# Expert rows summed in DRAM, and query products spread over the attention prologue

### Which function is being tuned?

```python
# x: (1, 2048, 256); ctx_1024: (1, 1601, 256); 16 heads of 16
x = _layernorm(x + L0_attn(x))
x = _layernorm(x + L0_xattn(x, ctx_1024, mask))     # keys where mask == 0 are left out
x = _layernorm(x + L0_ffn(x))
x = _layernorm(x + L1_attn(x))
x = _layernorm(x + L1_xattn(ctx_1024, x))           # all 1601 keys
x = _layernorm(x + L1_ffn(x))

def L1_ffn(x, w_router, w_gate, w_up, w_down):      # 8 experts, 704 hidden
    topw, topi = top_k(softmax(x @ w_router.T), 2)
    topw = topw / sum(topw)
    h = silu(x @ w_gate[e].T) * (x @ w_up[e].T)     # of each expert e
    return sum over the two chosen e of topw[e] * (h @ w_down[e].T)
```

### What does the change do?

Attention: only the first chunk's queries are made ahead of the items. The other six query products stand between items on TensorE, the first difference of each chunk between items on VectorE, and the second one goes to GpSimd. SyncE loads half of the keys, stores and loads the first queries, and brings the context and the other half of the keys behind them. Value tiles come at the end of the first pass.

Experts: a row carries four more words (token number, lesser weight, gap of the weights, best expert). VectorE weighs each tile's rows as it copies them, and GpSimd adds them by an indirect DMA with `compute_op=ALU.add` to `sums`, which begins as a copy of x. Behind the last add four plain loads bring `sums` back. `rows_out`, its clearing and the gathers go; `rows_in` is cleared later in the program.

```diff
+            Q_PRODUCT_AT = {n * (1 if window else 3): (1 + n // 2, n % 2) for n in range(6)}
+            Q_REST_AT = {2: 1, 4: 2, 6: 3} if window else {6: 1, 12: 2, 18: 3}
+            VALUES_FROM = 7 if window else 19
...
+                early_keys[a].all_stored(eng)
+                load_keys(0)
+                all_free(eng)
+                for i in range(4):
+                    eng.dma_start(Qst[96:97, i, :, :].rearrange("o h t -> o (h t)"),
+                                  io["ones"][0:1, :]).then_inc(const_rows.sem, 16)
+                store_parts(0, 0)
+                stored[0].wait(eng, 48)
+                load_q(eng, 0, 0, 0)
+                load_q(eng, 1, 1, 0)
+                store_parts(0, 1)
                 ctx_free(eng)
                 eng.dma_start(ctx_w, io["ctxT"][:, :, bass.ds(start, keys)]).then_inc(ld_ctx.sem, 16)
+                stored[0].wait(eng, 96)
+                load_q(eng, 2, 2, 0)
+                for m in range(2):
+                    store_parts(1, m)
+                load_keys(1)
+                for c in range(2, NC):
...
             @part("pe")
             def _(eng):
                 banks_free(eng)
                 eng.wait_ge(ld_w, 16 * (1 + HG))
-                for c in range(NC):
-                    ready(eng, c)
-                    for m in range(2):
-                        if c >= 2:
-                            q_rest1.wait(eng, c - 2, m + 1)
-                        product(eng, ps[:, 4 + 2 * (c % 2) + m, :], wq, m, X, c).then_inc(q_mm.sem, 1)
+                for m in range(2):
+                    q_product(eng, 0, m)
...
             @part("dve")
             def _(eng):
-                for c in range(NC):
...
+                q_rest(eng, 0)
+                q_third(eng, 0)
...
             @part("pool")
...
+                for c in range(1, NC):
+                    q_third(eng, c)
...
                         first_pass(i, n, s, s, s < 2)
                         s += 1
+                        if i == 0 and n in Q_PRODUCT_AT:
+                            q_product(eng, *Q_PRODUCT_AT[n])
...
                         item(i, n, s, s)
                         s += 1
+                        if i == 0 and n in Q_REST_AT:
+                            q_rest(eng, Q_REST_AT[n])
...
-                eng.dma_start(rows_out[bass.ds(j * P, P), :], y[:, u, :]).then_inc(y_stored[u], 16)
...
+            eng.wait_ge(added, final * 16 + 16)
+            for i in range(4):
+                eng.dma_start(acc[:, 4 * i:4 * i + 4, 0:D],
+                              sums[4 * i * P:(4 * i + 4) * P, :].rearrange("(t p) d -> p t d", p=P))\
+                    .then_inc(gathered[i], 16)
...
-            eng.wait_ge(all_stored, 1)
-            for t in range(NT):
-                for r in range(2):
-                    eng.indirect_dma_start(back[:, r, t, :], None, rows_out[:, :],
-                                           bass.IndirectOffsetOnAxis(ap=place[:, r, t:t + 1], axis=0))\
-                        .then_inc(gathered[t // 4], 16)
+            def add_rows(j, u):
+                eng.wait_ge(y_out, j + 1)
+                if not first(j):
+                    eng.wait_ge(added, j * 16)
+                eng.sem_inc(may_add, 1)
+                eng.wait_ge(rows_cleared, 48)
+                eng.indirect_dma_start(sums[:, :], bass.IndirectOffsetOnAxis(ap=slot_id[:, u:u + 1], axis=0),
+                                       y[:, u, :], None, compute_op=ALU.add).then_inc(added, 16)
...
+            eng.wait_ge(r_exp, 1)
+            link(eng.tensor_copy(acc[:, :, ROW_BEST], top_f[:, :, 0]))
+            link(eng.tensor_scalar(wts[:, 2, :], wts[:, 1, :], 1.0, None, ALU.add))
+            link(eng.reciprocal(wts[:, 2, :], wts[:, 2, :]))
+            link(eng.tensor_tensor(wts[:, 3, :], wts[:, 2, :], wts[:, 1, :], ALU.mult))
+            link(eng.tensor_copy(acc[:, :, ROW_LESSER], wts[:, 3, :]))
+            link(eng.tensor_tensor(acc[:, :, ROW_GAP], wts[:, 2, :], wts[:, 3, :], ALU.subtract))
...
             def copy_y(j, u):
                 eng.wait_ge(dn_mm, j + 1)
+                eng.tensor_scalar(y[:, u, :], ps[:, 7, 0:D], slot_wt[:, u:u + 1], None, ALU.mult).then_inc(y_out, 1)
+
+            def read_slots(j, u):
+                eng.wait_ge(xt_mm, j + 1)
                 if not early(j):
-                    eng.wait_ge(y_stored[u], j // 2 * 16 if isinstance(j, int) else (j - u) * 8)
-                eng.tensor_copy(y[:, u, :], ps[:, 7, 0:D]).then_inc(y_out, 1)
+                    eng.wait_ge(added, j * 16 - 16)
+                eng.tensor_scalar(slot_best[:, u:u + 1], rows[:, u, ROW_BEST:ROW_BEST + 1],
+                                  tile_expert_f[:, bass.ds(j, 1)], None, ALU.is_equal).then_inc(slot_read, 1)
+                eng.tensor_copy(slot_id[:, u:u + 1], rows_id[:, u, ROW_ID:ROW_ID + 1])
+                eng.wait_ge(slot_read, j * 2 + 1)
+                eng.tensor_scalar(slot_wt[:, u:u + 1], rows[:, u, ROW_GAP:ROW_GAP + 1], slot_best[:, u:u + 1],
+                                  rows[:, u, ROW_LESSER:ROW_LESSER + 1], ALU.mult, ALU.add).then_inc(slot_read, 1)
...
                 for t in range(4 * i, 4 * i + 4):
-                    for r in range(2):
-                        step_of(eng.scalar_tensor_tensor(out=acc[:, t, :], in0=back[:, r, t, :],
-                                                         scalar=wts[:, 2 + r, t:t + 1], in1=acc[:, t, :],
-                                                         op0=ALU.mult, op1=ALU.add))
-                        eng.wait_ge(chain, steps[0])
-                    step_of(eng.bn_stats(stats[:, t, :], acc[:, t, :]))
+                    step_of(eng.bn_stats(stats[:, t, :], acc[:, t, 0:D]))
```

More of the change, by code:

```diff
@@ L40 @@
 TILES = 2 * T // P + NE
+ROW = D + 4
+ROW_ID, ROW_LESSER, ROW_GAP, ROW_BEST = range(D, ROW)
 MIN_PAIRS = (2 * T // P - 4) // 2
@@ L248, in place_of @@
             return f32(e0[0] - int(np.prod(shape)), *shape)
-        acc = place_of(NT, D)
+        acc = place_of(NT, ROW)
+        acc_id = acc.bitcast(I32)
+        spare_row = f32(ffn_at, ROW)
         upper, scan_keep, row_start = place_of(P), place_of(NE * NT), place_of(TILES)
@@ L260, in decoder @@
         tile_expert, tile_pairs = place_of(TILES).bitcast(I32), place_of(1).bitcast(I32)
-        in_use = place_of(TILES // 2 - 2)
+        in_use, used = place_of(TILES // 2 - 2), place_of(1)
+        slot_best, slot_wt, slot_id = place_of(2), place_of(2), place_of(2).bitcast(U32)
         wts, stats, aggr, std = place_of(4, NT), place_of(NT, 6), place_of(NT, 2), place_of(2, NT)
-        rows, rowsT, h_rows = place_of(2, D), place_of(2, 2, P), place_of(2, FE)
+        rows, rowsT, h_rows = place_of(2, ROW), place_of(2, 2, P), place_of(2, FE)
         hiddenT, silu, y = place_of(FT, P), place_of(2, HALF), place_of(2, D)
-        back = f32(WA, 2, NT, D)
-        rows_in = nc.dram_tensor("rows_in", (TILES * P, D), F32, kind="Internal")
-        rows_out = nc.dram_tensor("rows_out", (TILES * P, D), F32, kind="Internal")
+        rows_id = rows.bitcast(U32)
+        rows_in = nc.dram_tensor("rows_in", (TILES * P, ROW), F32, kind="Internal")
+        sums = nc.dram_tensor("sums", (T + P, D), F32, kind="Internal")
         ld_x = [sem(f"ld_x{i}") for i in range(NC)]
@@ L276, in decoder @@
         ld_lru = sem("ld_lru")
-        ld_mean, rows_cleared = sem("ld_mean"), sem("rows_in_cleared")
+        spare_set = sem("spare_row_and_ids_set")
+        ld_mean, rows_cleared = sem("ld_mean"), sem("rows_in_cleared_and_sums_begun")
         consts_set, consts_dve = sem("out_weights_cleared"), sem("keep_and_rate")
@@ L867, in attend @@
             ld_ctx = count("ld_context", 16)
-            k_rows = [count(f"k_rows{g}", 16 * len(K_PART)) for g in range(2)]
-            const_rows = count("constant_rows", 16 * 6)
+            K_LOADS = len(K_PART) + 2
+            k_rows = [count(f"k_rows{g}", 16 * K_LOADS) for g in range(2)]
+            const_rows = count("constant_rows", 16 * 4)
             q_rows = [count(f"q_rows{i}", 4 * 96) for i in range(4)]
@@ L886, in _, with load_keys @@
                     start = eng.value_load(window_at[0:1, 1:2], min_val=0, max_val=(NKT - n_kt) * P)
-                early_keys[a].all_stored(eng)
-                for g in range(2):
+                mask_src = mask_rows if a == 0 else io["pad_row"]
+                def load_keys(g):
                     keys_free[g](eng)
                     at = at_head(g * H // 2)
+                    heads = slice(at, at + H // 2)
                     for r, j in enumerate(K_PART):
-                        eng.dma_start(Kst[DH * r:DH * (r + 1), at:at + H // 2, :],
+                        eng.dma_start(Kst[DH * r:DH * (r + 1), heads, :],
@@ L893, in _ @@
                                       kparts[a][j].rearrange("(h d) t -> d h t", d=DH)
                                       [:, g * H // 2:(g + 1) * H // 2, bass.ds(start, keys)]).then_inc(k_rows[g].sem, 16)
[L895 to L899, removed]
```

(109 more changed lines are left out.)

10 lines of the change are left out of this document (2 added, 8 removed).

### What did one profiled run look like?

One profiled execution on the slowest core, in us unless ns is written; L12 is line 12 of the kernel. 1 busy time (PEld: TensorE's weight loads), 2 busy tenths in 40 slices (PEclk: granted clock), 3 DMA queues, 4 the chain that ended last, 5 costly groups with the idle time before them and its releaser, 6 DMA issues.

```text
span 2217.0 us, 27165 instructions
## 1 busy us (share of the span) xinstructions
PE 1857.7 (84%) x7552; PEld 797.6 (36%) x7553; DVE 1084.9 (49%) x1481; ACT 932.1 (42%) x1663; POOL 262.7 (12%) x215
## 2 busy tenths in 40 slices
PE   6789969999799685848999999999996369999980
PEld 2334422332244232313333333333322346666650
DVE  4663258776211324439887688788741212111215
ACT  3331236677411424232777677577684012211210
POOL 4143010000200202120000000000002410000005
PEclk9999979999899797977999999999998589999995
DMA  9101051100100002280000000000003510000003
GB/s 332 34 31 46 0 118 30 30 27 11 54 0 0 5 0 25 22 144 22 8 16 9 9 16 8 9 15 8 2 1 162 215 46 24 28 28 28 26 26 111
DMA packets 64088, 95.78 MB, mean 43 GB/s; under 512 B 11504, under 2 KB 56752, under 8 KB 62074
## 3 DMA queue, kind: packets, MB, share of 16 engines
q1 hardware_dynamic: 60922, 86.21, 13.4%
q0 software_dynamic: 3072, 8.39, 1.2%
HBM read 65.20 MB, written 28.97 MB: 42 GB/s over the span
## 4 chain that ended last, share of the span: by engine, by line
PE 55%; DVE 5%; issue 5%; POOL 3%; ACT 3%; DMA 1%; SPq 0%; DVEq 0%; ACTq 0%; POOLq 0%
PE ps L517 9%; PE ps L1793 9%; PE ps L1148 8%; PE ps L1170 8%; PE ps L1107 8%; PE ps L1808 5%; DVE arena L1302 2%; PE ps L1450 2%; PE ps L1205 1%; POOL rows_in L1902 1%; PE ps L441 1%; POOL arena L1907 1%; PE ps L1801 1%; DMA qparts<-arena 1%; ACT arena L1861 1%
## 5 line engine op out<-in xcount | busy, mean ns | idle before, releaser
L1251 ACT ACTIVATE arena<-ps 128x512 f32<-128x512 f32 x1088 | 575.1, 600 | 242.9 <-PE ps L1170 241.4
L1302 DVE TENSOR_REDUCE arena<-ps 128x1 f32<-128x802 f32 (+1 forms) x512 | 480.6, 985 | 106.2 <-PE ps L1107 104.9
L517 PE MATMUL ps<-arena 128*128 (+1 forms) x832 | 383.0, 621 | 73.6 <-DVE arena L1591 23.2
L1107 PE MATMUL ps<-arena 97*128 97x401 bf16 (+2 forms) x1280 | 347.9, 354 | 47.8 <-DVE arena L1302 18.1
L1170 PE MATMUL ps<-arena 100*128 100x512 bf16 x1088 | 370.2, 385 | 10.0 <-ACT arena L1251 5.2
L1148 PE MATMUL ps<-arena 128*32 128x512 f32 x2176 | 289.8, 605 | 1.4 <-ACT arena L1251 1.4
L517 PEld LDWEIGHTS ps<-arena 128*128 128x128 f32 x832 | 164.3, 199 | 291.2 <-issue 291.2
L1793 PE MATMUL ps<-arena 128*128 x608 | 198.8, 470 | 29.3 <-ACT arena L1861 29.3
L1107 PEld LDWEIGHTS ps<-arena 97*128 97x128 bf16 x1280 | 114.1, 99 | 237.4 <-DVE arena L1302 109.3
L1170 PEld LDWEIGHTS ps<-arena 100*128 100x128 bf16 x1088 | 104.9, 98 | 260.4 <-ACT arena L1251 186.5
L1988 DVE TENSOR_TENSOR arena<-ps,arena 128x352 f32<-128x352 f32 x76 | 40.0, 526 | 269.4 <-ACT arena L1868 197.3
(11 more groups left out here) (187 smaller groups left out, 1451.4 us busy)
## 6 DMA issues: line engine op xcount, KB each, us to landing
arena<-in_experts_w SPq DMA_DIRECT2D x8, 2176.0 KB, 16.9
arena<-qparts SPq DMA_DIRECT2D x192, 64.0 KB, 2.3
qparts<-arena SPq DMA_DIRECT2D x48, 128.0 KB, 2.0
rows_in<-arena SPq DMA_DIRECT2D x1, 5120.0 KB, 35.5
arena<-in_ctxT SPq DMA_DIRECT2D x3, 1664.0 KB, 9.6
kparts<-arena SPq DMA_DIRECT2D x24, 208.0 KB, 2.4
arena<-kparts SPq DMA_DIRECT2D x12, 416.0 KB, 14.6
arena<-rows_in SPq DMA_DIRECT2D x38, 128.0 KB, 2.0
```

The lines of the kernel that those rows point to most:

```text
L517: ins = eng.matmul(out, w[:, k, m * P:(m + 1) * P], x[:, k, tok(c)], start=k == 0, stop=k == ktiles - 1)
L1107: ins = eng.matmul(slot_banks(s_static)[:, x, 0:n_keys], Qst[0:97, ring, heads[x], q * P:(q + 1) * P], Kst[0:97, at_head(ring * HG + heads ...
L1251: eng.activation(probs[:, keys_of(u, kt) % 2, h, :], ring_bank(r), ACT.Exp, bias=0.0).then_inc(ring_read.sem, 1)
L1302: eng.tensor_reduce(MX[:, par, heads[0] * QT + q, n % 2:n % 2 + 1], got, AX.XY, ALU.max).then_inc(slot_free.sem, 1)
```

### How fast was the old version?

| what | value |
|---|---|
| median of 3 runs | 2223.26 us (2219.47 to 2227.24) |
| the profiled execution, its own time | 2219.07 us |
| its span | 2217.0 us |
| mean granted TensorE clock | 0.925 |
| TensorE busy | 1857.7 us (84%) |
| VectorE / ScalarE / GpSimd busy | 1084.9 / 932.1 / 262.7 us |
| chain that ended last: PE | 55% |
| DMA in the first slice of 40 | 332 GB/s |
| 38 expert tiles on TensorE | 1790 to 2157 us, 9.6 us each |
| 32 indirect gathers on GpSimd, each | 963 ns busy |
| context load of one attention | 1664 KB, 9.6 us to landing |

### What did the forecast say?

Waits rather than TensorE were taken to bound the three places changed: the kernel's end and both attention prologues. 2223 - 36 (end) - 9 (narrow) - 18 (wide) + 1 (small steps) = 2161 us, range 2147 to 2179.

### What happened to the run time?

Change in run time: -2.5%.

The changed kernel takes 2167.94 us (median of 4 runs, 2165.84 to 2170.81) against 2225.25 us of the kernel before beside it: a ratio of 0.9747, with a 95% interval of 0.9722 to 0.9771. That is 57.3 us less. The profiled executions have spans of 2164.0 and 2217.0 us, and their difference of 53.0 us is what the traces can place.

A forecast was written before the change was run, and what follows sets the result against it.

The forecast's parts named there:

- the end of the kernel: Behind the last expert rows: one indirect add (5 us) and four plain loads (8 us) replace 32 indirect gathers, saving 36 us.
- The add hides in the tiles: Expert tiles, 9.6 us each: added VectorE and GpSimd work hides if an add lands in under about 9 us.
- The strongest way to a slower kernel: Chained indirect adds set the tile time: at 13 us each, 130 us more, about 2290 us; chance of slower 0.05.
- The wide prologue: Start of the wide attention: first reduction at about 975 instead of 998.3 us, less 4 us of first differences; gain 18 us.
- The narrow prologue: Start of the narrow attention: first reduction at about 312.5 instead of 325.9 us, less 4 us of first differences; gain 9 us.
- the first differences that the forecast had: Three chunks' first differences between reductions on VectorE, 1.3 us each, cost 4 us per attention.
- some products at half clock cost a little more: Attention prologues: a small extra cost of some products running at half clock, given no size of its own.
- The small terms: Six small steps ahead of the scatters cost 1.2 us; clearing 6 MB at the start was already hidden.
- Six more steps ahead of the scatters: Six small added steps before the token rows are scattered cost 1.2 us.

The follow-up runs named there:

- the expert part alone: The kernel before with only the expert-stage hunks of the change (sums added in DRAM, plain loads, later clearing), attention as before: 2190.91 us, ratio 0.9843.

### Why was the prediction right, and where its steps missed?

The forecast was 2161 us, 2147 to 2179; 2167.94 us was measured. The gain was forecast as 62 us and came out as 57; the traces place 53.0 us of it, and the runs of the kernel before spread over 8.5 us (2219.5 to 2228.0 us), so part of the closeness may be chance.

**Main cause: the end of the kernel.** The forecast was that 32 indirect gathers behind the last expert tile, replaced by one add and four plain loads, would save 36 us. The traces show 34.1 us, and the expert part alone took the kernel from 2223.6 to 2190.9 us. From the copy of the last rows VectorE had to wait 44.2 us for the rows of the last four row tiles; now the first sums are there after 8.4 us and VectorE waits no more. That the pace of issue was the cost, not the bytes, was shown by a kernel that fetched the same 2 MB of sums with 16 indirect gathers: it took 14.1 us more, 1.26 us for each gather on GpSimd. The forecast allowed 5 us for the add and 8 us for the loads; the whole wait measured 8.4 us, because the first of the four loads had landed after 3.7 us and VectorE worked while the others landed. Against that, two things were counted in its favour. The statistics of twelve row tiles, which used to hide in the gathers, now stand in the open and take 5.9 us. And the forecast let 16 two-input updates leave the last part: 32 are gone in all, but only 8 of them stood behind the last gather, 4.2 us with the waits between them. These errors nearly cancel, so the 36 us are close partly by luck.

**The add hides in the tiles: right.** The strongest way to a slower kernel was an add so slow that the chain of adds would set the tile time. An add took 1.6 us of GpSimd's time and 3.8 us to land, in a tile of 9.6 us; TensorE's period did not change. The Trainium skill ("Collectives: The Full Stack", the section on the bandwidth ceiling) says of the reduce step of a collective that it reads two sources where a copy reads one. Carried over to this add, which is an inference, it should land later than a copy of as many rows. The trace agrees in direction: 3.8 us against 2.4 us for the indirect scatters of the kernel before and 1.7 us for its plain store; that the second read is the cause is not shown. The Trainium skill's page "DMA: Bandwidth & Descriptors" (Anatomy of one DMA) fits a transfer issued by GpSimd as 2.0 us plus the bytes over 436 GB/s, an estimate of 2.3 us for 128 KB; the plain gathers landed after 2.7 us. The trace roughly agrees. What set the old end was not this landing but the 1.25 us from one issue to the next.

**The wide prologue: nearly right.** Forecast 18 us, measured 16.1 us. Its first reduction came at 971.1 us (forecast 975), helped by 2.8 us won earlier. The first scores were issued 10.9 us sooner behind the query products, and VectorE, which no longer splits all four chunks first, then began to reduce 0.9 us behind them and not 14.4 us: 13.5 us less. A run with the key and context loads put ahead of the first queries again lost 6.4 us inside the prologue, so at least that much is due to the order of transfers. The first pass itself grew from 44.9 to 53.2 us, 8.3 us where the forecast had 4 us and "a little more".

**The narrow prologue: the step that failed.** The forecast was 9 us: a start of the reductions 13.3 us earlier, less 4 us of VectorE's work between them. The start was as forecast (312.55 us), but from there to the units' first key product it took 29.0 us instead of 17.5, 11.5 us more where the forecast had 4 us, and only 2.0 us were left. Up to the finished row maxima 7.7 us were added, of which 3.8 are the first differences that the forecast had. The term that was mis-sized is the six half products on TensorE, put down as "some products at half clock cost a little more": they account for most of the rest. In the narrow form there are only eight items, each 1.23 us of VectorE, and a half product of 1.88 us (3.12 at half clock) behind six of them makes TensorE the bound at 2.15 us an item. Moving the products of two chunks into TensorE's idle time ahead of the first item gave 4.6 us back and brought the kernel to 2161.7 us.

The other 3.9 us lie between the finished row maxima and the first key product, and the forecast had no term for them. The value products now stand in that stretch, and the row maxima, ready 5.7 us earlier than before, are stored at the same time as before, because SyncE stores them behind all query parts and now also loads half of the keys in between; TensorE waited 2.5 us for them. In the run with the key loads put ahead again they were stored 3.5 us earlier and that wait was gone. A kernel that takes only those key loads out of the way in the narrow form was not run.

**The small terms.** Six more steps ahead of the scatters: forecast 1.2 us, measured 1.6 us (the router's products came 19.9 us earlier, the first scatter 18.3). The tile stage ended 0.9 us better than it started, without a cause shown.

The range held because the one large term was read from a wait whose ends both stood in the trace. The narrow term was wrong because the cost of moved work was taken per instruction and not held against the pace of the loop that it moved into, and because a queue that keeps its order was given new entries ahead of a store that other work waits for.

### What carries over to other kernels?

When work is moved between the steps of a loop that two engines share, add it to the busy time of its own engine per step and compare that with the other engine's step; with few and short steps it can become the bound even if it is a small sum. Look first for an idle stretch of the same engine ahead of the loop. Where a chain ends in many indirect transfers of one size, count them times the issue interval on GpSimd: merging results in DRAM as they arise, one add per tile, turns that chain into a single add and plain loads.

### What did the runs show of the hardware?

An indirect add of 128 rows of 1 KB into DRAM kept GpSimd for 1.56 us, where a plain gather or scatter of the same rows kept it for 0.95 us, and landed after 3.8 us against 2.7 and 2.4 us. 38 such adds beside the expert tiles left the period of a tile at 9.6 us.

Taking work from TensorE can slow what is left on it: with the products of two chunks moved ahead, the granted clock in the wide first pass was 0.50 (1.2 GHz) from 970 to 980 us, where the changed kernel, with products between its items and some 4 us later in its course, had 1.00 (2.4 GHz) from 975 to 995 us. The half product at the end of the slow stretch took 3.62 us; at the full clock one takes 1.88 us.

One small store can wait long behind large loads on the same queue: 12.9 us to landing with 4.1 MB of keys and context ahead of it, where the median of all such stores of 128 KB was 2.0 us in the same kernel, the one before the change.
